# Scaling the down weights by the second gate on GpSimd instead of scaling the output on VectorE

## The chip, the cores and the metric

The kernel runs on the 8 cores of one Trainium2 chip, as one program on each core with its own share of the tokens. The metric is the device time in microseconds (us) of the slowest core. The cores do not talk to each other, so the slowest core's own program decides.

Each core has five engines that run their own instruction queues in order and wait for each other by semaphores: TensorE (PE; its weight loads are listed as PEld), VectorE (DVE), ScalarE (ACT), GpSimd (POOL) and SyncE (SP), which issues the transfers here.

## What is computed

One transformer block with adaptive normalisation: attention, then a mixture of 8 experts of which each token uses 2. The part that matters here is the last one, with the gates `ga` and `gb` taken from a modulation vector:

```python
    mod = (_silu(L0_c) @ L0_wmod).reshape(L0_c.shape[0], 6, 1, -1)
    sa, ca, ga, sb, cb, gb = (mod[:, 0], mod[:, 1], mod[:, 2], mod[:, 3], mod[:, 4], mod[:, 5])
    gb = (2 * (gb >= 0) - 1) * jnp.maximum(jnp.abs(gb), 0.25)
    ...
    h = _layernorm(x, axis=-1) * (1 + cb) + sb
    x = x + gb * _L0_ffn_ref(h, ...)

    # in _L0_ffn_ref, for token t and expert e
    glu = gate * jax.nn.sigmoid(gate * ALPHA)
    act = (up + 1.0) * glu
    expert_out = jnp.einsum('eti,eih->eth', act, down_proj) + down_proj_bias[:, None, :]
    out = jnp.einsum('te,eth->th', scores, expert_out)
```

Everything is float32. `gb` has one value per output column, so `gb * out` can be had by scaling the output, or by scaling the columns of `down_proj` and `down_proj_bias`.

## The kernel before

**Tiling.** There are 1024 tokens in 8 tiles of 128 (P). Each core computes keys and values for all tokens, but queries, attention output and experts for one tile of 128 tokens alone. D is 256, in two chunks of 128. The kernel is written by hand: one function per engine holds that engine's instructions in order, and every wait stands in the code. No planner or scheduler moves anything.

**Stages of one core.** (1) Loads, modulation vector, first normalisation, projections: about 0 to 27 us. (2) Attention scores, exponentials and values: about 27 to 67 us. During this stage GpSimd computes the gates (L376 to L384, into the tile `gates`, whose row 1 is `gb` on all 128 partitions), folds the first gate into `w_out` (L389) and then takes the low parts of the expert weights (L368: a difference of a raw weight tile and its rounded copy, 128x512, sixteen times). (3) Second normalisation, router and scores: about 68 to 75 us. The last GpSimd instruction of the kernel is the inverse deviation of this normalisation, at L325. (4) The experts: about 73 to 94 us. (5) The end: two VectorE instructions and the output transfer.

**The expert stage.** TensorE first does `gate_up(e)` for the experts 0 to 5 (each: a bias matmul at L1065 and six matmuls at L1096, L1097, L1101 into a PSUM bank). Then for e from 0 to 7 it does, in this order, `activation_rows(e)` (L1110: two transposes of expert e's activation), `gate_up(e + 6)` while there is one, for e = 0 the bias matmul with `b_down` (L1137), and `down(e - 1)` (L1119); `down(7)` ends it. All down matmuls add into one PSUM bank. A float32 matmul of the code is listed as two, so the trace counts four at L1119 per expert.

**ScalarE** takes for each expert the tanh of the gate half (L527) and the up half times half the score (L532), and copies the transposed activation out of PSUM (L539). **VectorE** does three instructions per expert, each of 256 elements per partition: `gated` (L793: the activation buffer in SBUF plus one, times the PSUM bank), and `product`, which is first a clamp of the up part in SBUF between two per-partition values (L801), and then, behind a semaphore on it, the minimum and product of two SBUF buffers (L805), which signals `act_ready` to TensorE. There are four activation buffers, and the tanh of expert e waits until the transposes of expert e - 4 are done.

**Names.** `w_down(e)` is expert e's down weights, 128x2x256, in the SBUF that held the modulation weights (`w_mod_b`, experts 0 to 3) and the first expert weights (`gu_first`, experts 4 to 7); `down_in` says that they have arrived. `b_down` is 8x256. `score_ready` counts the two score instructions of VectorE (L780, L781). `x1` is the residual that the output is added to, `out_sb` the tile that is stored; in the profile `out_sb` shows as `attn_raw`, `x1` as `x_sb`, and the activations and up parts as `probs`.

## Time and profile before

| | |
|---|---|
| time, median of 3 runs | 99.05 us (99.03 to 99.17) |
| the profiled execution | 98.94 us |
| its span on the slowest core (core 2) | 97.2 us; the other cores 94.3 to 96.7 us |
| TensorE busy | 82.9 us, 85% of the span |
| VectorE busy | 62.9 us, 65% |
| ScalarE busy | 48.6 us, 50% |
| GpSimd busy | 42.8 us, 44%; nothing after 70.2 us |
| chain of work that ended last | TensorE 67%, VectorE 11%, transfers 9%, ScalarE 7% |

A row of the timeline gives the start in us from the beginning of the span, the duration in us, the engine, the line of the kernel, the operation and its tiles as output<-inputs, the shapes, and how many instructions were merged into the row; in brackets stands how long the engine had been idle before it and what released it. A duration runs from the start of an instruction to its end and includes any time that it was held up after it started. Instructions of one engine overlap a little at their edges. A row without brackets followed the one before it with no noted idle time.

### The profile page before, as it was taken

Reading aid. Unit: us, or ns where it says so; the run is one execution under the profiler, and the core shown is the slowest. Engines: PE = TensorE matmul, PEld = TensorE weight load, DVE = VectorE, ACT = ScalarE, POOL = GpSimd, SP = SyncE. Lnnn points to the kernel's source line nnn. Section 1 sums busy time; section 2 is a strip of 40 time slices with the busy share of each in tenths; the row PEclk is TensorE's granted clock in tenths of the full one; section 3 lists DMA queues with packets and bytes.
Section 4 is the critical chain, followed back from the end, with each engine's and each line's share of the span. In section 5 each row is a group of like instructions: output and inputs, shape, how many; then the busy total and the mean of one; then the engine's idle time right before and its main releaser. Section 6 shows DMA issues by size and latency. Waiting matters only on the chain.

```text
span 97.2 us, 1621 instructions; the slowest of 8 cores (94.3 to 97.2 us)
## 1 busy us (share of the span) xinstructions
PE 82.9 (85%) x525; PEld 63.4 (65%) x525; DVE 62.9 (65%) x170; ACT 48.6 (50%) x108; POOL 42.8 (44%) x46
## 2 busy tenths in 40 slices
PE   0670399999997999999999999994999999999970
PEld 0660499797985988555644546462898878688850
DVE  0243635799989889879998374787469494446221
ACT  5000401545467889989676989620132643328310
POOL 7320320699200478999999869596200000000000
PEclk9999999999999999999999999999999999999999
DMA  2699999964997800697000000000000000000001
GB/s 51 110 79 240 376 200 296 350 258 118 354 320 199 331 3 3 236 341 293 0 0 0 0 7 0 0 3 0 0 7 0 0 0 0 3 0 0 0 0 54
DMA packets 2648, 10.28 MB, mean 106 GB/s; under 512 B 440, under 2 KB 704, under 8 KB 1744
## 3 DMA queue, kind: packets, MB, share of 16 engines
q1 hardware_dynamic: 2640, 10.18, 34.0%
q8 instruction: 4, 0.07, 0.3%
q14 instruction: 4, 0.03, 0.1%
HBM read 10.05 MB, written 0.13 MB: 105 GB/s over the span
## 4 chain that ended last, share of the span: by engine, by line
PE 67%; DVE 11%; DMA 9%; ACT 7%; issue 2%; SPq 1%; DVEq 0%
PE ps L956 9%; DMA w_mod_a<-in_wmod_a 9%; PE ps L971 9%; PE ps L1119 7%; PE ps L924 5%; PE ps L827 4%; PE ps L1096 4%; PE ps L1097 4%; PE ps L1101 4%; PE ps L867 3%; PE ps L857 3%; DVE neg_half L668 3%; PE ps L833 2%; PE ps L981 2%; ACT probs L475 2%; DVE qx L654 2%
## 5 line engine op out<-in xcount | busy, mean ns | idle before, releaser
L668 DVE TENSOR_REDUCE neg_half<-ps 128x1 f32<-128x512 f32 x32 | 20.4, 684 | 2.4 <-PE ps L924 2.2
L475 ACT ACTIVATE probs<-ps 128x512 f32<-128x512 f32 (+1 forms) x40 | 19.2, 521 | 3.4 <-PE ps L956 3.0
L956 PE MATMUL ps<-queries,keys 128*128 128x512 f32 (+1 forms) x40 | 15.3, 417 | 0.2 <-ACT probs L475 0.2
L368 POOL TENSOR_TENSOR queries<-early,gu_high 128x512 fp32r<-128x512 f32 x8 | 10.8, 1372 | 2.4 <-DVE gu_high L692 2.4
L924 PE MATMUL ps<-keys,queries 128*128 128x512 f32 x32 | 11.5, 421 | 0.3 <-ACT queries L438 0.3
L833 PE MATMUL ps<-first_sb 128*128 128x128 f32 x48 | 8.4, 333 | 3.3 <-DMA first_sb<-in_first 3.3
L956 PEld LDWEIGHTS ps<-queries,keys 128*128 128x128 f32 x40 | 7.3, 188 | 6.0 <-issue 2.5
L325 POOL TENSOR_TENSOR rstd<-var_eps,minus_half 128x2 f32<-128x2 f32 (+1 forms) x5 | 3.7, 735 | 14.9 <-DVE var_eps L571 14.9
L833 PEld LDWEIGHTS ps<-first_sb 128*128 128x128 f32 x48 | 7.8, 244 | 3.4 <-DMA first_sb<-in_first 3.3
L971 PE MATMUL ps<-probs,v_op 128*32 128x256 f32 x128 | 9.6, 389 | 0.0
L368 POOL TENSOR_TENSOR gu_low_own<-gu_first,gu_high 128x512 fp32r<-128x512 f32 x4 | 5.1, 1283 | 9.0 <-ACT gu_high L489 9.0
L827 PE MATMUL ps<-silu_rep,w_mod_a 128*128 128x1 f32 x16 | 3.5, 351 | 4.5 <-DMA w_mod_a<-in_wmod_a 4.5
L539 ACT COPY probs<-ps 128x256 f32<-128x256 f32 x8 | 3.0, 372 | 7.8 <-PE ps L1110 7.7
L793 DVE SCALAR_TENSOR_TENSOR probs<-probs,ps 128x256 f32<-128x256 f32 x8 | 3.3, 417 | 5.4 <-ACT probs L532 5.4
L827 PEld LDWEIGHTS ps<-silu_rep,w_mod_a 128*128 128x128 f32 x16 | 3.5, 330 | 4.8 <-issue 4.8
L411 ACT ACTIVATE early<-x_sb,minus_mean,rstd 128x256 f32<-128x256 f32 x4 | 2.4, 599 | 8.2 <-DVE minus_mean L588 8.2
L924 PEld LDWEIGHTS ps<-keys,queries 128*128 128x128 f32 x32 | 5.8, 188 | 1.0 <-issue 0.5
L1096 PE MATMUL ps<-gu_high,keys 128*128 128x512 f32 x16 | 6.4, 401 | 0.0
L692 DVE CAST gu_high<-early 128x512 fp32r<-128x512 f32 x8 | 5.5, 736 | 0.0
L564 DVE BATCH_NORM_STATS2 stats<-x_sb 128x6 f32<-128x256 f32 x8 | 3.0, 417 | 3.8 <-DMA x_sb<-in_x 3.8
L971 PEld LDWEIGHTS ps<-probs,v_op 128*32 128x32 f32 x128 | 2.8, 108 | 4.0 <-ACT probs L475 2.1
L867 PEld LDWEIGHTS ps<-w_qkv,early 128*128 128x128 f32 x32 | 4.5, 224 | 1.1 <-ACT early L418 0.6
(141 smaller groups left out, 175.3 us busy)
## 6 DMA issues: line engine op xcount, KB each, us to landing
early<-in_wgu SPq DMA_DIRECT2D x3, 1024.0 KB, 5.8
x_sb<-in_x SPq DMA_DIRECT2D x4, 256.0 KB, 8.1
w_mod_b<-in_wmod_b SPq DMA_DIRECT2D x1, 1024.0 KB, 11.1
gu_first<-in_wgu SPq DMA_DIRECT2D x1, 1024.0 KB, 13.1
w_mod_b<-in_wdown SPq DMA_DIRECT2D x1, 1024.0 KB, 5.9
gu_first<-in_wdown SPq DMA_DIRECT2D x1, 1024.0 KB, 7.3
w_mod_a<-in_wmod_a SPq DMA_DIRECT2D x1, 512.0 KB, 9.0
w_qkv<-in_wqkv SPq DMA_DIRECT2D x1, 384.0 KB, 8.0
```

What stands on the lines that cost most here:

```text
L368: nc.gpsimd.tensor_tensor(gu_low[e][:, c, :], w_gu[e // 2][:, e % 2, c, :], gu_high[:, e, c, :].bitcast(F32), ALU.subtract).then_inc(gu_lo, 1)
L475: nc.scalar.activation(probs[:, quad % PROB_BUFS, kt % 4, cols], ps[:, MAX_BANKS + n % SCORE_BANKS, cols], ACT.Exp, scale=1.0 / HD).then_i ...
L668: nc.vector.tensor_reduce(neg_half[:, n, half:half + 1], ps[:, at % MAX_BANKS, :], AXIS_X, ALU.max, negate=True).then_inc(max_done, 1)
L692: nc.vector.tensor_copy(gu_high[:, e, c, :], w_gu[e // 2][:, e % 2, c, :]).then_inc(gu_hi_dve, 1)
L827: last = nc.tensor.matmul(col, w[:, c, at:at + P], silu_rep[:, c, 0:1], start=(c == 0), stop=(c == C - 1))
L833: nc.tensor.matmul(ps[:, bank, 0:P], ident, ident, start=True, stop=True)
L867: last = nc.tensor.matmul(ps[:, 4 + half, at:at + 2 * KV], hT[:, c, t * P:(t + 1) * P], w_qkv[:, c, D:QKV], start=(c == 0), stop=(c == C - 1))
L924: nc.tensor.matmul(ps[:, at % MAX_BANKS, :], q_max[:, g, i, :], k_op[:, g // 2, half * BLK:(half + 1) * BLK], start=True, stop=True).then_ ...
L956: nc.tensor.matmul(ps[:, MAX_BANKS + n % SCORE_BANKS, cols], k_op[:, u // 2, kt * P:(kt + 1) * P], q_exp[:, u, heads, :].rearrange("p i t ...
L971: last = nc.tensor.matmul(ps[j * VW:(j + 1) * VW, 6, cols], v_op[:, 4 * part + j, u, :], probs[:, quad % PROB_BUFS, j, cols], start=(part ...
L1096: nc.tensor.matmul(ps[:, bank, :], h2_high[:, c, :], gu_high[:, e, c, :], start=False, stop=False)
L1119: last = nc.tensor.matmul(ps[:, 0, 0:D], actT[:, e % 2, c, :], w_down(e)[:, c, :], start=False, stop=(e == EXPERTS - 1 and c == IC - 1))
```

## The change

The multiply of the output by the second gate goes. In its place GpSimd, as the last thing in its queue, multiplies the bias rows `b_down` and then each expert's `w_down(e)`, in place, by `gates[:, 1, :]`. It starts when both score instructions are done (`score_ready` is 2) and the bias has arrived, and waits for each half of the down weights. `bdown_gated` and `down_gated` count what is scaled. TensorE's bias matmul waits for `bdown_gated` and each `down(e)` for `down_gated` instead of the arrival of the data. VectorE's last step is one addition of the PSUM bank and `x1`; its waits on `gates_ready` and on the multiply are gone with the multiply.

```diff
--- before.py
+++ after.py
@@ -232,7 +232,8 @@
         gu_hi, gu_hi_dve, gu_lo, h2_hi_act, h2_hi_dve, h2_lo = map(sem, ("gu_hi", "gu_hi_dve", "gu_lo", "h2_hi_act", "h2_hi_dve", "h2_lo"))
         gu_full, tanh_ready, up_scaled, glu_ready, up_ready, act_ready, aT_full, aT_ready = map(
             sem, ("gu_full", "tanh_ready", "up_scaled", "glu_ready", "up_ready", "act_ready", "aT_full", "aT_ready"))
-        down_done, out_gated, out_ready, bounds_ready = map(sem, ("down_done", "out_gated", "out_ready", "bounds_ready"))
+        down_done, out_ready, bounds_ready, down_gated, bdown_gated = map(
+            sem, ("down_done", "out_ready", "bounds_ready", "down_gated", "bdown_gated"))
 
 
         MISC = [("shift", 0, 0)]
@@ -396,6 +397,14 @@
                 gu_low_part(i)
 
             inverse_deviation(PAIRS, slice(KT, KT + 1))
+
+            pool.wait_ge(score_ready, 2)
+            pool.wait_ge(bdown_in, 16)
+            nc.gpsimd.tensor_tensor(b_down[:, :], b_down[:, :], gates[0:EXPERTS, 1, :], ALU.mult).then_inc(bdown_gated, 1)
+            for e in range(EXPERTS):
+                pool.wait_ge(down_in[e // (EXPERTS // 2)], 16)
+                nc.gpsimd.tensor_tensor(w_down(e), w_down(e), gates[:, 1:2, :].to_broadcast([P, IC, D]),
+                                        ALU.mult).then_inc(down_gated, 1)
 
         @block.scalar
         def _(act):
@@ -813,11 +822,8 @@
 
 
             dve.wait_ge(down_done, EXPERTS)
-            dve.wait_ge(gates_ready, 1)
-            nc.vector.tensor_tensor(out_sb, ps[:, 0, 0:D], gates[:, 1, :], ALU.mult).then_inc(out_gated, 1)
-            dve.wait_ge(out_gated, 1)
             dve.wait_ge(x1_ready, 1)
-            nc.vector.tensor_tensor(out_sb, out_sb, x1, ALU.add).then_inc(out_ready, 1)
+            nc.vector.tensor_tensor(out_sb, ps[:, 0, 0:D], x1, ALU.add).then_inc(out_ready, 1)
 
         @block.tensor
         def _(pe):
@@ -1113,7 +1119,7 @@
 
             def down(e):
 
-                pe.wait_ge(down_in[e // (EXPERTS // 2)], 16)
+                pe.wait_ge(down_gated, e + 1)
                 pe.wait_ge(aT_ready, e + 1)
                 for c in range(IC):
                     last = nc.tensor.matmul(ps[:, 0, 0:D], actT[:, e % 2, c, :], w_down(e)[:, c, :], start=False,
@@ -1132,7 +1138,7 @@
                 if e + GU_AHEAD < EXPERTS:
                     gate_up(e + GU_AHEAD)
                 if e == 0:
-                    pe.wait_ge(bdown_in, 16)
+                    pe.wait_ge(bdown_gated, 1)
                     pe.wait_ge(scoreT_ready, 1)
                     nc.tensor.matmul(ps[:, 0, 0:D], scoreT[:, :], b_down[:, :], start=True, stop=False)
                 if e:
```

GpSimd, the end of its queue, before (L368 are the low parts, L325 the inverse deviation):

```order
L368 TENSOR_TENSOR queries<-early,gu_high 128x512 [waits score_full,gu_hi_dve] x4
L368 TENSOR_TENSOR keys<-early,gu_high 128x512 [waits score_full,gu_hi_dve]
L368 TENSOR_TENSOR keys<-early,gu_high 128x512 [waits gu_hi_dve]
L325 TENSOR_TENSOR rstd<-var_eps,minus_half 128x1 [waits var_ready]
L81 UNCONDITIONAL_BRANCH
```

and now (L403 is the bias, L406 the weights):

```order
L369 TENSOR_TENSOR keys<-early,gu_high 128x512 [waits gu_hi_dve]
L326 TENSOR_TENSOR rstd<-var_eps,minus_half 128x1 [waits var_ready]
L403 TENSOR_TENSOR b_down<-b_down,gates 8x256 [waits bdown_in,score_ready]
L406 TENSOR_TENSOR w_mod_b<-w_mod_b,gates 128x512 [waits down_in0] x4
L406 TENSOR_TENSOR gu_first<-gu_first,gates 128x512 [waits down_in1] x4
L81 UNCONDITIONAL_BRANCH
```

Nothing ahead of the inverse deviation has moved; nine instructions follow it.

VectorE, the last expert and the end, before (L793 to L805 are the three steps of an expert, L817 and L820 the end):

```order
L793 SCALAR_TENSOR_TENSOR probs<-probs,ps 128x256 [waits up_scaled,tanh_ready]
L801 TENSOR_SCALAR probs<-probs,up_least,up_most 128x256
L805 SCALAR_TENSOR_TENSOR probs<-probs 128x256 [waits up_ready,glu_ready]
L817 TENSOR_TENSOR attn_raw<-ps,gates 128x256 [waits gates_ready,down_done]
L820 TENSOR_TENSOR attn_raw<-attn_raw,x_sb 128x256 [waits x1_ready,out_gated]
L81 UNCONDITIONAL_BRANCH
```

and now:

```order
L802 SCALAR_TENSOR_TENSOR probs<-probs,ps 128x256 [waits up_scaled,tanh_ready]
L810 TENSOR_SCALAR probs<-probs,up_least,up_most 128x256
L814 SCALAR_TENSOR_TENSOR probs<-probs 128x256 [waits up_ready,glu_ready]
L826 TENSOR_TENSOR attn_raw<-ps,x_sb 128x256 [waits x1_ready,down_done]
L81 UNCONDITIONAL_BRANCH
```

One instruction is gone; the three steps of an expert are the same, at lines that are 9 higher. On TensorE no instruction moves; only the semaphores of the bias matmul and of the down matmuls differ, as the diff shows.

## Rows read from the trace of the kernel before

**Rows 1.** Chain of work that ended last, its end: start us, us, what.

```profile
92.36 1.74 PE ps L1119 x8
...
94.13 0.43 DVE attn_raw L817
...
94.59 0.43 DVE attn_raw L820
```

**Rows 2.** Timeline of TensorE in the expert stage.

```profile
81.22 0.38 PE L1110 MATMUL ps<-first_sb,probs 128*128 128x128 f32 x2
...
83.78 0.44 PE L1110 MATMUL ps<-first_sb,probs 128*128 128x128 f32 x2
...
85.70 1.02 PE L1119 MATMUL ps<-w_mod_b,probs 128*128 128x256 f32 x4
...
86.56 0.38 PE L1110 MATMUL ps<-first_sb,probs 128*128 128x128 f32 x2
...
87.64 0.38 PE L1110 MATMUL ps<-first_sb,probs 128*128 128x128 f32 x2
...
91.98 0.38 PE L1110 MATMUL ps<-first_sb,probs 128*128 128x128 f32 x2
```

**Rows 3.** Timeline of VectorE from the scores to the last expert.

```profile
74.81 0.23 DVE L781 TENSOR_SCALAR half_score<-kept,kept_sum 128x8 f32<-128x8 f32 x1
...
76.94 0.41 DVE L801 TENSOR_SCALAR probs<-probs,up_least,up_most 128x256 f32<-128x256 f32 x1
...
77.46 0.42 DVE L805 SCALAR_TENSOR_TENSOR probs<-probs 128x256 f32<-128x256 f32 x1
...
78.64 0.42 DVE L805 SCALAR_TENSOR_TENSOR probs<-probs 128x256 f32<-128x256 f32 x1
...
88.10 0.42 DVE L793 SCALAR_TENSOR_TENSOR probs<-probs,ps 128x256 f32<-128x256 f32 x1 [1.44 <-ACT probs L532]
...
90.14 0.42 DVE L805 SCALAR_TENSOR_TENSOR probs<-probs 128x256 f32<-128x256 f32 x1
```

**Rows 4.** GpSimd groups by line and shape: count | busy us, mean ns | idle before.

```profile
L376 POOL TENSOR_SCALAR w_mod_a<-gates_raw 128x512 f32<-128x512 f32 x1 | 1.9, 1935 | 0.0
...
L389 POOL TENSOR_TENSOR w_out<-w_out,gates 128x256 f32<-128x256 f32 x2 | 1.4, 737 | 0.1
...
L379 POOL TENSOR_TENSOR w_mod_a<-gates_raw,w_mod_a 128x512 f32<-128x512 f32 x1 | 1.3, 1288 | 0.1
```

**Rows 5.** Timeline of VectorE and GpSimd: a release, and two neighbouring subtractions.

```profile
12.83 0.17 DVE L571 TENSOR_SCALAR var_eps<-mean_var 128x2 f32<-128x2 f32 x1
...
13.08 0.69 POOL L325 TENSOR_TENSOR rstd<-var_eps,minus_half 128x2 f32<-128x2 f32 x1 [2.14 <-DVE var_eps L571]
...
48.70 2.52 POOL L368 TENSOR_TENSOR gu_low_own<-early,gu_high 128x512 fp32r<-128x512 f32 x2
```

**Rows 6.** Timeline of GpSimd and VectorE, 57.7 to 60.7 us.

```profile
57.78 1.43 POOL L368 TENSOR_TENSOR queries<-early,gu_high 128x512 fp32r<-128x512 f32 x1 [0.96 <-DVE gu_high L692]
...
57.96 1.54 DVE L692 CAST gu_high<-early 128x512 fp32r<-128x512 f32 x1
...
59.18 1.48 POOL L368 TENSOR_TENSOR queries<-early,gu_high 128x512 fp32r<-128x512 f32 x1
```

**Rows 7.** Timeline of GpSimd and VectorE, 65.8 to 67.1 us.

```profile
65.79 1.26 POOL L368 TENSOR_TENSOR keys<-early,gu_high 128x512 fp32r<-128x512 f32 x1
65.85 1.28 DVE L681 TENSOR_TENSOR attn<-summed,rden 128x64 f32<-128x64 f32 x1
```

**Rows 8.** Timeline of GpSimd and VectorE, 18.7 to 20.7 us.

```profile
18.71 1.80 POOL L332 MEMSET qx<- 128x2048 f32 x1
...
18.88 1.78 DVE L575 TENSOR_SCALAR early<-x_sb,mean_var,rstd 128x256 f32<-128x256 f32 x1
```

**Rows 9.** Timeline of GpSimd and VectorE, 20.5 to 21.4 us.

```profile
20.49 0.88 POOL L336 TENSOR_SCALAR b_gu_raw<-b_gu_raw 40x256 f32<-40x256 f32 x1
...
20.58 0.40 DVE L625 TENSOR_TENSOR k_f<-ps,rows_all 128x256 f32<-128x256 f32 x1
```

## The prediction

> **What bounds the kernel now.** I read the cores first (all eight have the same shape; core 2 is the slowest, at 97.2 us), then the chain of work that ended last, then the timelines of TensorE, VectorE and GpSimd from 72 us on. The chain is TensorE's from 72.6 us to 94.10 us, without a gap, and then two VectorE instructions: L817 (0.43) and L820 (0.43), which starts 0.46 us behind L817 [rows 1]. In the expert stage TensorE alone sets the pace. Its rows carry no idle time; at expert e it transposes the activations (L1110) at 81.22, 83.78, 86.56, 87.64 and then every 1.09 us until 91.98 [rows 2]. VectorE delivers each expert's activation (end of L805) well ahead: the first at 77.46 + 0.42 = 77.88, the last at 90.14 + 0.42 = 90.56, 1.42 us before TensorE takes it at 91.98 [rows 2, 3]. Its three instructions for one expert repeat every 1.18 us (L805 at 77.46 and 78.64), and L793 of expert 6 is the last that waits for ScalarE, at 88.10 [rows 3]. GpSimd has nothing at all after 70.2 us in this profile.
>
> **What is removed.** The multiply L817. The addition then reads PSUM and x1 and takes its place; L817 reads PSUM too and took 0.43, L820 reads SBUF alone and took 0.43, so the form costs nothing. The end moves by the distance of the two starts: 94.59 - 94.13 = 0.46 us [rows 1]. The output transfer and what follows move with it. So far: -0.46.
>
> **What is added on GpSimd.** One multiply of 8x256 and eight of 128x512, back to back from the moment score_ready reaches 2, which is the end of L781: 74.81 + 0.23 = 75.04 [rows 3]. GpSimd starts 0.08 behind a VectorE result it waits for (12.83 + 0.17 = 13.00, start 13.08) [rows 5], so the queue opens at 75.12. The 8x256 multiply is taken like the 256-wide one of L389, 0.74 [rows 4]: done at 75.85. The 128x512 multiply is 1.29 (L379), but neighbours in the queue overlap slightly: two subtractions of that size took 2.52 together [rows 5], so 1.26 is my pitch; 1.29 is the dear end, and the two-operation L376 at 1.94 the far bound [rows 4], as the repeated gate row as second operand has no row of its own. If nothing disturbed it, GpSimd would be done at 75.85 + 8 x 1.26 = 85.9.
>
> **TensorE's new waits.** b_down is scaled at 75.85, before the transposes at 81.22 behind which its matmul stands. down(0) runs after gate_up(7), at 85.70, and its weights are scaled at about 77.1; the last down runs after the transposes at 91.98 [rows 2], its weights at about 86.6 (below). All covered by 5 us or more.
>
> **What the added work does to VectorE: the term that decides.** VectorE and GpSimd hold each other up, and the rows show who wins. L681, with two SBUF inputs, took 1.28 for 64 elements a partition, where L805 takes 0.42 for 256: it started 0.06 after a GpSimd subtraction and ended 0.08 after it (65.79 + 1.26 = 67.05; 65.85 + 1.28 = 67.13) [rows 7]. L575, a tensor_scalar from SBUF to SBUF with two pointers like L801, was held by a memset from 18.88 to 20.66, 0.15 after its end [rows 8]. L625, with one input in PSUM and one in SBUF like L793, took 0.40 in the middle of a GpSimd instruction: not held [rows 9]. And they alternate: the cast of 57.96 waited for the subtraction that ended at 59.21, then ran ahead of the next one, which had started at 59.18 and took 1.48 [rows 6]. The GpSimd side pays too: the subtractions end at 59.21 and 60.66, 1.45 apart instead of 1.26, so 0.19; the first of them, started while a cast ran, took 1.43 instead of 1.29, so 0.14 [rows 4, 6]. I take 0.17.
>
> The Trainium skill, page "SBUF — State Buffer", section "Who interferes with whom", says the same as a rule: one exclusive lock, held for a whole instruction, that two-port copies and tensor_scalars need against any GpSimd work, and two-SBUF-input instructions against GpSimd reads. By that rule L793 stays free; these rows agree.
>
> So L801 and L805 are both held, L793 is not. Since L805 waits for L801 by semaphore (0.10 behind its end), GpSimd gets the port between them, and an expert on VectorE costs two multiplies: 2 x 1.26 + 0.04 for letting L801 pass (streams half as long as the cast; ends 0.15 after the release) + 0.17 for L805 (ends 0.28 after it, as the cast did) = 2.73. From the first: multiply 0 ends at 75.85 + 1.26 = 77.11; L801 of expert 0 stands in the queue since 76.94 [rows 3], so it goes first; multiply 1 ends at 77.11 + 1.26 + 0.04 = 78.41, L805 of expert 0 at 78.69. Then 81.42, 84.15 and 86.88 for experts 1 to 3. TensorE wants them at 81.22, 83.78, 86.56, 87.64 [rows 2], so none is late. The eighth multiply ends at 86.60, and VectorE is alone again: 86.88 + 4 x 1.18 = 91.6 for expert 7, plus 0.1 to TensorE = 91.7. TensorE wants it at 91.98. Of 1.42 us of cover 0.26 is left (1.06 lost to the lock, 0.1 for the signal), and none of the loss shows. ScalarE's inputs are there (L793 of expert 6 would start at 89.1, and they were ready at 88.10 [rows 3]).
>
> **If L801 loses the first handover** (76.94 is only 0.17 before the release), it runs after multiply 1 and each expert comes one multiply later: L805 at 79.95, 82.68, 85.41; the last multiply ends at 86.56, L801 of expert 3 at 86.71 and its L805 0.53 later, 87.24; expert 7 at 91.98, at TensorE 92.08, 0.10 late. Then the sum is -0.36. I take the first, since the cast in [rows 6] that had queued earlier went first.
>
> **Sum.** Profiled execution: 98.94 us (span 97.2 and 1.7 around it); 98.94 - 0.46 = 98.48. The median of the runs is 0.11 above it: 98.59, with 98.69 for the lost handover. I forecast **98.6**. No row offers a gain beyond 0.46: GpSimd's own work is off the chain, so less of it gains nothing; 98.45 allows for the spread of runs.
>
> **Rival 1: nothing left.** If letting L801 pass costs 0.17 like the cast (+0.13, four times) and each multiply 1.29 instead of 1.26 (+0.24 over eight), the cover of 0.26 is overrun by 0.50, and the gain is gone: 98.94 + 0.04, or 99.1 at the median. With the lost handover as well: 0.10 + 0.24 + 3 x 0.13 = 0.73 late, 99.3. For it: the cover is thin, and no row shows a tensor_scalar letting GpSimd pass. Chance 0.19.
>
> The Trainium skill, page "Perfetto Trace Analysis", section "Optimizing Scalar/DVE Operations", warns that moving operations between VectorE and GpSimd might not help, because they share a port; taken as a forecast it is this rival, and nothing in the trace excludes it.
>
> **Rival 2, slower: the gated step L793 is held too.** Its output and one input lie in SBUF. Then an expert costs three multiplies and 0.38, 4.16 us: L805 at 80.12, 84.28 and, the last multiply being over at 86.86, 87.5, 88.7 and so on to 93.46. TensorE starts the last transposes at 93.56 instead of 91.98, 1.58 late: -0.46 + 1.58 = +1.12, 100.2 us. It decides as soon as expert 7 comes 0.72 us later than worked out. The same end is reached by a dearer multiply: 0.72 / 8 = 0.09 more, 1.35 each, is break-even, and L376's 1.94 would give 8 x 0.65 = 5.2 - 0.26 - 0.46 = +4.5, 103.5. Against: [rows 9], and L379's operand has the same width and type. Chance 0.14 together.
>
> **Rival 3: the change does not do what it says**, TensorE waits for scaled weights. down(0) has 8.6 us of cover; down(7) would need multiplies of over 2.0 us, more than the dearest row. Chance 0.03.
>
> **Numbers.** The forecast, with both handovers, holds 0.60; 0.04 more lies between it and 98.85. About 0.2%, 0.2 us, is what a measurement of this kernel tells from no change. Faster: 0.64; same: 0.19; slower: 0.17, rivals 2 and 3. The range from 98.45 to 99.3 takes in rival 1 with both its dear terms and leaves rivals 2 and 3 out.
>
> **What the profile after would show.** One VectorE instruction between TensorE's last matmul and the output, 0.43 long. GpSimd busy from 75.1 to about 86.6, nine instructions, pitch 1.26 to 1.45. L801 and L805 of experts 0 to 3 at up to 1.5 us each and of experts 4 to 7 at 0.41; the VectorE step that was L793 unchanged at 0.42. VectorE's last L805 ending near 91.6, TensorE's last transposes still 17.2 us behind the start of the step that signals the score (91.98 - 74.81 before). If TensorE shows an idle gap before L1110, its length is what the lock gave back; if the gap stands before the down matmuls, rival 3 holds. I am wrong if the GpSimd pitch is above 1.35 or three multiplies pass per expert.

## The result, and the profile after

| | before | after |
|---|---|---|
| time, median | 99.11 us (99.03 to 99.18) | 108.21 us (106.6 to 108.65) |
| ratio | | 1.083, 95% interval 1.052 to 1.114 |
| profiled execution, its span | 98.94, 97.2 us (core 2) | 108.65, 106.9 us (core 7) |

Ratios are of fast runs alone (after: 106.6 and 108.01 us) and medians of all runs; the profiled execution after is one of the two slow ones, so what is read from it is set beside a fast one in the first experiment.

The forecast was 98.6 us, in a range up to 99.3. The changed kernel is 8 to 9 us slower.

The profile's page shows the loss in two rows: the slices of the granted clock, four of which fall to 6 and 5 tenths near the end, and, among the groups of instructions, one new costly row. It is a VectorE instruction on eight numbers per partition, the last of the four small ones that spread the scores; it stood at L785 before and took 0.23 us (the last line here is from the timeline before):

```profile
PEclk9999999999999999999999999999999965559999
...
L794 DVE TENSOR_SCALAR up_most<-kept,kept_sum 128x8 f32<-128x8 f32 x1 | 10.7, 10656 | 0.0
...
75.08 0.23 DVE L785 TENSOR_SCALAR up_most<-kept,kept_sum 128x8 f32<-128x8 f32 x1
```

GpSimd behaves as forecast in itself: the multiplies take 1.27 (experts 0 to 3) and 1.25 us (4 to 7) each, and none is slowed. The timelines of VectorE and GpSimd on core 7 (start, us, engine, line; answering to [rows 3] and to the empty end of GpSimd's queue before) show what that row is:

```profile
74.98 0.23 DVE L790 TENSOR_SCALAR half_score<-kept,kept_sum 128x8 f32<-128x8 f32 x1
...
75.25 10.66 DVE L794 TENSOR_SCALAR up_most<-kept,kept_sum 128x8 f32<-128x8 f32 x1
85.82 0.41 DVE L802 SCALAR_TENSOR_TENSOR probs<-probs,ps 128x256 f32<-128x256 f32 x1
...
86.66 0.43 DVE L814 SCALAR_TENSOR_TENSOR probs<-probs 128x256 f32<-128x256 f32 x1
...
104.28 0.42 DVE L826 TENSOR_TENSOR attn_raw<-ps,x_sb 128x256 f32<-128x256 f32 x1 [3.56 <-PE ps L1125]
...
75.29 0.73 POOL L403 TENSOR_TENSOR b_down<-b_down,gates 8x256 f32<-8x256 f32 x1 [4.94 <-DVE half_score L790]
75.99 5.00 POOL L406 TENSOR_TENSOR w_mod_b<-w_mod_b,gates 128x512 f32<-128x512 f32 x4
80.96 4.92 POOL L406 TENSOR_TENSOR gu_first<-gu_first,gates 128x512 f32<-128x512 f32 x4
```

`up_most` (L794) started at 75.25, 0.04 us before GpSimd's first multiply, and ended at 85.91, 0.03 us after the end of the ninth (80.96 + 4.92 = 85.88). It did not wait for one multiply but for all nine: VectorE was locked out. Once they are over, the steps of each expert take 0.40 to 0.43, as before. TensorE's timeline answers to [rows 2]; brackets give its idle time:

```profile
80.95 0.62 PE L1107 MATMUL ps<-gu_high,keys 128*128 128x512 f32 x2
87.14 0.69 PE L1116 MATMUL ps<-first_sb,probs 128*128 128x128 f32 x2 [5.57 <-DVE probs L814]
...
88.05 0.63 PE L1102 MATMUL ps<-gu_high,keys 128*128 128x512 f32 x1
...
91.89 0.69 PE L1116 MATMUL ps<-first_sb,probs 128*128 128x128 f32 x2
...
96.72 0.38 PE L1116 MATMUL ps<-first_sb,probs 128*128 128x128 f32 x2
```

The windows of core 7, columns as their head says, show a second loss behind the first:

```profile
core 7: us, PE busy (x) PEld busy (x) DVE busy (x) ACT busy (x) POOL busy (x), PEclk, DMA share, GB/s
74.00:81.60 7.60, 7.57 (x34) 5.71 (x32) 7.46 (x8) 3.13 (x9) 6.31 (x6) 1.00 0.00 0
81.60:87.10 5.50, 0.00 (x0) 0.00 (x0) 5.40 (x5) 0.00 (x0) 4.27 (x4) 0.91 0.00 0
87.10:91.90 4.80, 4.76 (x12) 2.98 (x12) 4.31 (x12) 1.02 (x3) 0.00 (x0) 0.50 0.00 0
91.90:96.70 4.80, 4.80 (x14) 3.86 (x14) 1.17 (x3) 1.02 (x3) 0.00 (x0) 0.54 0.00 2
96.70:104.20 7.50, 7.50 (x41) 6.20 (x39) 2.25 (x6) 3.54 (x10) 0.00 (x0) 1.00 0.00 0
```

TensorE stood for 5.6 us. In the next 9.6 us it was granted 0.50 and 0.54 of its clock (column PEclk), so it ran nearly all of that time at the lower of its two levels, 1.2 instead of 2.4 GHz. One matmul of gate_up now takes 0.63 (L1102, 88.05), where two together took 0.62 ahead of the gap (80.95) and one alone 0.39 to 0.40; the two transposes take 0.69 and, with the clock back, 0.38 (96.72).

**The account.** From 98.94 to 108.65 us, stretch by stretch (core 2 before, core 7 after):

- Everything ahead of the second score step: 74.98 - 74.81 = +0.17.
- From the start of that step to the first transposes: 87.14 - 74.98 = 12.16 us, before 81.22 - 74.81 = 6.41 [rows 2, 3]: +5.75, the lockout.
- From there to the third transposes: 96.72 - 87.14 = 9.58, before 86.56 - 81.22 = 5.34: +4.24, the clock.
- From there to the start of VectorE's final step: 104.28 - 96.72 = 7.56, before 94.13 - 86.56 = 7.57 [rows 1, 2]: -0.01.
- One final instruction instead of two: -0.46.

The sum is +9.69, against 108.65 - 98.94 = 9.71.

The lockout is the same on all eight cores: the second stretch took 12.16 to 12.21 us (before 6.41 to 6.44). The clock's share is not: the third stretch took 9.21 to 9.66 us on four cores and 6.77 to 7.33 on the other four (before 5.30 to 5.34). On core 0 (span 103.0) it was 92.87 - 86.10 = 6.77, +1.43, with a granted clock of 0.50 up to 89.0 us and of 0.97 from there. The slowest core sets the time. That would also explain why the runs scatter by 2 us where the kernel before scatters by 0.15, but only one execution after was profiled.

### The profile page after: what moved, and what is told of

Read it like the earlier page. It is cut to its first block, busy times and chain, and to the rows that moved or that the text cites. A ratio compares the mean times of both kernels' runs of the same rounds, so it can differ in the third digit from the quotient of the medians.

```text
span 106.9 us, 1629 instructions; the slowest of 8 cores (103.0 to 106.9 us)
## 1 busy us (share of the span) xinstructions
PE 86.6 (81%) x525; PEld 65.4 (61%) x525; DVE 72.6 (68%) x169; ACT 48.6 (45%) x108; POOL 53.3 (50%) x55
## 4 chain that ended last, share of the span: by engine, by line
PE 53%; DVE 17%; issue 10%; DMA 9%; ACT 6%; SPq 1%; POOL 1%; DVEq 0%
DMA w_mod_a<-in_wmod_a 9%; PE ps L962 9%; PE ps L977 8%; PE ps L1125 7%; PE ps L833 4%; PE ps L930 4%; DVE neg_half L677 3%; PE ps L1116 2%; PE ps L863 2%; PE ps L839 2%; PE ps L987 2%; ACT probs L484 2%; DVE qx L663 2%; PE ps L1071 2%; PE ps L949 2%
## 5 line engine op out<-in xcount | busy, mean ns | idle before, releaser
L794 DVE TENSOR_SCALAR up_most<-kept,kept_sum 128x8 f32<-128x8 f32 x1 | 10.7, 10656 | 0.0
L1116 PE MATMUL ps<-first_sb,probs 128*128 128x128 f32 x16 | 3.7, 316 | 5.6 <-DVE probs L814 5.6
L1102 PE MATMUL ps<-gu_high,keys 128*128 128x512 f32 x16 | 7.3, 459 | 0.0
L802 DVE SCALAR_TENSOR_TENSOR probs<-probs,ps 128x256 f32<-128x256 f32 x8 | 3.3, 416 | 5.2 <-ACT probs L541 5.2
L1116 PEld LDWEIGHTS ps<-first_sb,probs 128*128 128x128 f32 x16 | 2.3, 156 | 7.3 <-DVE probs L814 6.6
```

Source lines behind the costliest of these rows:

```text
L794: nc.vector.tensor_scalar(up_most[:, :], kept[:, :], kept_sum[:, :], 0.5 * (1.0 + LIMIT), ALU.mult, ALU.mult).then_inc(bounds_ready, 1)
L1102: nc.tensor.matmul(ps[:, bank, :], h2_high[:, c, :], gu_high[:, e, c, :], start=False, stop=False)
L1116: last = nc.tensor.transpose(ps[:, 7, c * P:(c + 1) * P], act_sb[:, e % EXPERT_BUFS, c * P:(c + 1) * P], ident)
```

## The experiments

Edits are against the changed kernel; `...` marks lines left out. In each experiment the kernel before was measured too, on the same chip; "before" beside a time in us means that one. Where no interval stands beside it, a variant's time is of one or two executions.

### When and how long VectorE is locked out

**Start 0.3 us later**, so that `up_most` is over when the multiplies begin.

```diff
-            pool.wait_ge(score_ready, 2)
+            pool.wait_ge(bounds_ready, 2)
```

> GpSimd's nine multiplies start on bounds_ready 2, that is after the fourth small VectorE instruction (up_most), about 0.3 us later than in the changed kernel. Nothing else differs. Theory A (starvation: while GpSimd has further multiplies ready in its queue, a VectorE instruction that it holds gets no turn at all): up_most takes 0.23, but the first clamp (L810) is now held from 76.9 to about 86.2, 9 us, TensorE's gap before the first transposes is 5 to 6 us, the time stays at 106 to 109 us. Theory B (a coincidence of two starts 0.04 us apart made up_most lose, otherwise the two take turns as the casts and subtractions of the kernel before do): clamps and products of experts 0 to 3 take up to 1.5 us each, no gap on TensorE, 98.5 to 99.4 us.

Measured: 107.73 us, before 98.81, ratio 1.084 (1.076 to 1.092). This is theory A. `up_most` takes 0.23 and the next instruction of its kind, the clamp of expert 0, is held in its place; the gated step ahead of it, with one input in PSUM, is not. The last multiply ends at 80.40 + 4.91 = 85.31, the clamp at 76.29 + 9.17 = 85.46:

```profile
75.95 0.42 DVE L802 SCALAR_TENSOR_TENSOR probs<-probs,ps 128x256 f32<-128x256 f32 x1 [1.31 <-ACT probs L541]
76.29 9.17 DVE L810 TENSOR_SCALAR probs<-probs,up_least,up_most 128x256 f32<-128x256 f32 x1
...
75.41 5.02 POOL L406 TENSOR_TENSOR w_mod_b<-w_mod_b,gates 128x512 f32<-128x512 f32 x4
80.40 4.91 POOL L406 TENSOR_TENSOR gu_first<-gu_first,gates 128x512 f32<-128x512 f32 x4
...
86.05 0.69 PE L1116 MATMUL ps<-first_sb,probs 128*128 128x128 f32 x2 [5.32 <-DVE probs L814]
...
95.20 0.38 PE L1116 MATMUL ps<-first_sb,probs 128*128 128x128 f32 x2
```

The clock's part shows here too: from the first to the third transposes 95.20 - 86.05 = 9.15 us on this core and 9.05 on one other; on the remaining six 6.71 to 7.04.

**Half the queue.** The loop scales four experts; the other weights stay unscaled.

```diff
-            for e in range(EXPERTS):
+            for e in range(EXPERTS // 2):
...
-                pe.wait_ge(down_gated, e + 1)
+                pe.wait_ge(down_gated, min(e + 1, EXPERTS // 2))
+                pe.wait_ge(down_in[e // (EXPERTS // 2)], 16)
```

> GpSimd scales the bias and the weights of experts 0 to 3 only; the weights of experts 4 to 7 stay unscaled (that part of the computation is left out). The queue is 0.73 + 4 x 1.26 = 5.8 us instead of 10.8. Theory A: up_most is held for the whole shorter queue, 75.25 to 81.0, about 5.8 us; the first product is ready at about 82.2, TensorE waits some 1 us before its first transposes and its clock does not fall for long; about 99.5 to 101 us. Theory B: up_most is held by a number of multiplies that has nothing to do with the length of the queue; if it is held by the first contact, for as long as GpSimd is busy, B predicts the same here, so this run measures the size and e1 decides the cause.

Measured: 99.91 us (one run), before 98.81. The hold is the length of the queue: 5.78 us for five multiplies, 10.66 for nine. TensorE waits 0.69 us, and its granted clock behind that gap is 1.00 on all cores. The first transposes come 82.61 - 75.34 = 7.27 us after the second score step, +0.86 against before, and the stretch behind them takes 5.39, +0.05. So this run costs about 1 us and not half of 9: most of the hold is covered, and only what goes beyond the cover is paid, with the clock on top where the gap is long.

```profile
75.61 5.78 DVE L794 TENSOR_SCALAR up_most<-kept,kept_sum 128x8 f32<-128x8 f32 x1
...
82.61 0.44 PE L1116 MATMUL ps<-first_sb,probs 128*128 128x128 f32 x2 [0.69 <-DVE probs L814]
```

**Start at the first product**, to see whether an instruction with two SBUF inputs fares as the clamp does.

```diff
-            pool.wait_ge(score_ready, 2)
+            pool.wait_ge(up_ready, 1)
```

> The multiplies start on up_ready 1, when the first clamp (L810) is done, about 2.3 us later than in the changed kernel. The first VectorE instruction to meet them is the product (L814), which reads two SBUF tiles at one element per cycle, and not a tensor_scalar. If the starvation takes every held instruction, this product is held for the whole queue, 77.5 to 88, some 10.5 us, and the time is 1 to 3 us above that of e1. If it takes only instructions of the clamp's kind (the kernel before shows a two-input instruction passing between neighbours at 49.3 us), the product is held for one multiply, 0.7 to 1.5 us, and the next clamp (expert 1) for the rest, about 9 us; about the same total.

Measured: 109.05 us, before 98.82. The instruction with two SBUF inputs is held for the whole queue, as the clamp is:

```profile
76.72 10.81 DVE L814 SCALAR_TENSOR_TENSOR probs<-probs 128x256 f32<-128x256 f32 x1
...
76.69 0.73 POOL L403 TENSOR_TENSOR b_down<-b_down,gates 8x256 f32<-8x256 f32 x1 [7.28 <-DVE probs L810]
77.39 4.98 POOL L406 TENSOR_TENSOR w_mod_b<-w_mod_b,gates 128x512 f32<-128x512 f32 x4
82.33 4.91 POOL L406 TENSOR_TENSOR gu_first<-gu_first,gates 128x512 f32<-128x512 f32 x4
```

### What lets VectorE in

**A wait of each multiply on the one before it.**

```diff
             for e in range(EXPERTS):
                 pool.wait_ge(down_in[e // (EXPERTS // 2)], 16)
+                pool.wait_ge(down_gated, e) if e else pool.wait_ge(bdown_gated, 1)
```

> Each multiply waits on the semaphore of the one before it, so that GpSimd finishes each and starts the next with a gap of some 0.07 us, as L379 to L384 have it in the kernel before. Theory A: the gaps let VectorE in: up_most is held for one multiply (0.7 us), the clamps and products for one each, and the schedule is the one predicted plus 8 x 0.07: 98.6 to 99.6 us. If GpSimd's request is renewed before VectorE's is served even then, the hold stays at 10 us or more and the time at 107 to 109 us.

> e3_own_wait again, with rounds. It is the schedule that the prediction worked out for the changed kernel (one VectorE instruction between two multiplies), with 0.13 us more per multiply for the wait. In its profile the last product came 0.64 us behind TensorE's pace. Expected against before: -0.46 + 0.6, within 0.3% of before.

Measured: 99.30 us in one run, before 98.81; measured again, 99.21 (ten runs), before 99.10, ratio 1.002 (1.000 to 1.004). The order of work is the one that the prediction worked out for the changed kernel, with the waits added. In the first of the two runs, shown below, products end at 79.12, 81.98, 84.83, 87.68, 2.86 apart (forecast 2.73). GpSimd stands for 0.14 us ahead of each multiply, and the multiplies follow each other at about 1.43 us. The last product ends at 92.56, and TensorE's last transposes start at 92.62: 17.69 after the score step, against 17.17 before. These 0.52 us take back the 0.46 gained.

```profile
79.37 1.05 DVE L811 TENSOR_SCALAR probs<-probs,up_least,up_most 128x256 f32<-128x256 f32 x1
80.52 1.46 DVE L815 SCALAR_TENSOR_TENSOR probs<-probs 128x256 f32<-128x256 f32 x1
...
92.14 0.42 DVE L815 SCALAR_TENSOR_TENSOR probs<-probs 128x256 f32<-128x256 f32 x1
...
76.11 5.59 POOL L407 TENSOR_TENSOR w_mod_b<-w_mod_b,gates 128x512 f32<-128x512 f32 x4
...
92.62 0.44 PE L1117 MATMUL ps<-first_sb,probs 128*128 128x128 f32 x2
```

**Multiplies spread out.** The bias and expert 0 go ahead of the inverse deviation, where GpSimd idles; the weights of expert e wait for VectorE's activation e, so that no two of them stand one behind the other.

```diff
+            def gate_down(e): (the loop's body)
+            (bias multiply and gate_down(0) here)
             inverse_deviation(PAIRS, slice(KT, KT + 1))
-            pool.wait_ge(score_ready, 2)
-            (bias multiply)
-            for e in range(EXPERTS):
+            for e in range(1, EXPERTS):
+                pool.wait_ge(act_ready, e + 1)
+                gate_down(e)
```

> The same nine multiplies at other times: the bias and the weights of expert 0 ahead of the inverse deviation (GpSimd is idle there from 67.0 to 69.6 us), then the weights of expert e only after VectorE has delivered the activation e (act_ready e+1), so that no two multiplies stand back to back behind each other. Both theories: a clamp or product is held by one multiply at most (up to 1.3 us), experts 1 to 3 lose about 1 us each of 6 us of cover, experts 4 to 6 fall into VectorE's own waits of 1.3 to 1.4 us. Nothing of it on the path: 98.94 - 0.46, 98.6 us at the median. If the early pair delays the inverse deviation, up to 0.2 more.

> e4_paced again, with five rounds, beside e3b on one chip. The full gain of the removed multiply, -0.46 us, a ratio of 0.995.

Measured: 98.52 us, before 98.81, ratio 0.994 (0.990 to 0.998); measured again, 98.72 (six runs), before 99.10, ratio 0.995 (0.993 to 0.997). This version is a little faster than the kernel before, and the size fits the 0.46 us that the removed multiply is worth (0.46 / 99.1 = 0.0046). Each clamp is held by one multiply at most (up to 1.28 us), and TensorE never waits in the expert stage; from the score step to the final step it is 93.62 - 74.28 = 19.34, before 19.32.

```profile
80.69 1.29 POOL L401 TENSOR_TENSOR w_mod_b<-w_mod_b,gates 128x512 f32<-128x512 f32 x1 [0.76 <-DVE probs L818]
...
80.85 1.27 DVE L814 TENSOR_SCALAR probs<-probs,up_least,up_most 128x256 f32<-128x256 f32 x1
82.23 0.42 DVE L818 SCALAR_TENSOR_TENSOR probs<-probs 128x256 f32<-128x256 f32 x1
...
93.62 0.42 DVE L830 TENSOR_TENSOR attn_raw<-ps,x_sb 128x256 f32<-128x256 f32 x1 [2.72 <-PE ps L1129]
```

**The removed part alone.** No multiply on GpSimd; the second gate is left out.

```diff
-            (the nine multiplies, their waits and semaphores)
```

> The final multiply is gone and nothing takes its place on GpSimd: the second gate is left out of the computation. This is the removed part of the change alone. All theories: -0.46 us against before, 98.4 us here (before 98.8 on this chip), and the ceiling for any placement of the nine multiplies.

Measured: 98.57 us, before 98.90, ratio 0.998 (0.994 to 1.001). The interval holds both 0.995 and no change, so the time does not decide; in the trace the final step starts 94.31 - 75.00 = 19.31 after the score step (before 19.32) and is one instruction.

### What the clock cost

**Small matmuls in the gap**, 48 and then 24 calls.

```diff
+            keep_warm(7, 48)        # second run: keep_warm(7, 24)
             for e in range(EXPERTS):
                 activation_rows(e)
```

> The changed kernel with 48 more small matmuls of TensorE (128 columns, into a free part of bank 7) in front of the first transposes, that is in the gap in which it waits for VectorE: 48 x 0.11 = 5.3 us of the 5.6. If the second part of the loss (the two gate_up and the bias matmul behind the gap take 9.6 us instead of 5.3 at a granted clock of 0.50 to 0.54) comes from the clock alone, that part goes: 108.2 - 4.2 = about 104 us, with granted clock 1.0 behind the gap. If it comes from something else, the time stays above 107.

> As e9_kept_warm with half the small matmuls: each float32 matmul turned out to be two rows, so that the 48 took 10.9 us instead of the 5.3 reckoned and overran the gap by 4.7; 24 take 5.4 us and end just before the first activation is there. The clock stays up (granted 1.0 behind the gap, as e9 showed), so the stretch from the first transposes to the third takes 5.3 us and not 9.6: 108.2 - 4.2 = 104 us. If the clock had nothing to do with it: 108.

Measured: 109.21 us with 48, before 98.82; the calls are two rows each, took 10.88 us and overran the gap, which is why the expected 104 was missed. But the stretch from the first to the third transposes was 97.12 - 91.78 = 5.34, as in the kernel before. With 24: 104.75 us, before 98.90, ratio 1.062 (1.057 to 1.067); the stretch 92.71 - 87.31 = 5.40 at a clock of 1.00, and no core's was above 5.40. So with the clock kept up the changed kernel loses 104.75 - 98.90 = 5.85 us, the lockout less the 0.46 gained. The clock makes up the rest: 2.1 us by the two ratios (1.083 and 1.062), 3.5 by the two medians.

```profile
81.57 5.52 PE L839 MATMUL ps<-first_sb 128*128 128x128 f32 x48
87.31 0.44 PE L1116 MATMUL ps<-first_sb,probs 128*128 128x128 f32 x2 [0.23 <-DVE probs L814]
...
92.71 0.38 PE L1116 MATMUL ps<-first_sb,probs 128*128 128x128 f32 x2
...
86.50:92.00 5.50, 5.27 (x27) 3.85 (x26) 4.98 (x14) 2.05 (x6) 0.00 (x0) 1.00 0.00 0
```

### Why the kernel before shows turns

[Rows 6] show a cast of VectorE passing between two subtractions of GpSimd that follow each other without a gap. Eight runs went after what is different here. The first four change the multiplies themselves; all four start on `bounds_ready`, as the first experiment does, and are to be compared with it.

A second, satisfied wait on each multiply:

```diff
+                pool.wait_ge(score_full, 1)
```

> As e1_after_bounds (multiplies start on bounds_ready 2), but every multiply of weights carries a second wait, on a semaphore that was satisfied long before, as the subtractions of the kernel before carry two. The question left by e1 is why a cast got its turn between two subtractions and a clamp gets none between two multiplies. Theory W (a second wait makes GpSimd's sequencer let go between two instructions, even if nothing has to be waited for): the pitch grows from 1.25 to about 1.26 or more and the clamps are held for one multiply each; 98.5 to 99.4 us. Theory O (it has to do with the operations or their operands): the first clamp is held for 9 us as in e1; 107 to 108 us.

A full tile as second operand:

```diff
-                ... gates[:, 1:2, :].to_broadcast([P, IC, D])
+                ... gate_mag[:, :, :]       # filled with two copies of the gate row before
```

> As e1_after_bounds, but the gate row is first copied twice into a 128x512 tile, so the multiplies read two full tiles instead of a tile and a repeated row. Theory O in the form that the repeated operand keeps the port: clamps are held for one multiply each, 98.5 to 99.4 us. Theory W, and starvation by any queue without gaps: the first clamp is held for 9 us, 107 to 108 us.

Another output tile, and in the next run subtractions with an fp32r output:

```diff
-                nc.gpsimd.tensor_tensor(w_down(e), w_down(e), ..., ALU.mult)
+                nc.gpsimd.tensor_tensor(scratch[:, e, :, :], w_down(e), ..., ALU.mult)       # then F32R, ALU.subtract
```

> As e1_after_bounds, but the eight multiplies write a tile of their own instead of the weights (the scaled weights are not used, so the second gate is applied to the bias alone). Theory P (a multiply in place keeps the port for its successor, since input and output are the same tile): the clamps get their turn after one multiply each, 98.5 to 99.4 us. Theory Q (any queue of ready GpSimd instructions does): the first clamp is held for 9 us, 107 to 108 us.

> As e12_other_tile, with subtractions that write fp32r, the form of L368 in the kernel before; the second gate is applied to the bias alone. Theory Q: the first clamp is held for 9 us here too, 107 to 108 us, and the casts of the kernel before got their turn for another reason than the form of the GpSimd instruction. Theory F (the form decides: subtractions with a rounded output let VectorE in, multiplies don't): held for one instruction each, 98.5 to 99.4 us.

Measured: 108.11, 107.59, 107.78 and 107.82 us, before 98.8 to 98.9. The first clamp is held for 9.20, 9.22, 9.17 and 9.20 us, as in the first experiment (9.17). None of the four matters. (The last two runs leave the scaled weights unused, so the second gate is applied to the bias alone.)

Then the moment at which the later multiplies become ready:

```diff
# all on bounds_ready for the start, as in the first experiment
+                if e: pool.wait_ge(glu_ready, 1)                        # late release
+                if e % 2: pool.wait_ge(glu_ready, (e + 1) // 2)         # alternating release
+                elif e:   pool.wait_ge(up_ready, e // 2)
```

> As e1_after_bounds, but the second and all later multiplies of weights wait for glu_ready 1, the end of VectorE's first gated step, which comes some 0.08 us after the first clamp (L811 here) has started, and 0.3 us before the first multiply of weights ends. GpSimd so still runs without a gap; only the moment at which the later multiplies become ready moves from before the clamp's request to behind it. Theory S (first come, first served: what GpSimd's sequencer could hand over before VectorE's request goes first, however many instructions it is; this is why the casts of the kernel before got in, as the next subtraction waited for a cast that ended after the last cast had started): the first clamp is held for one multiply at most (about 0.5 us), the product behind it is then held for the remaining seven, about 9 us; 107 to 108 us. Theory Q (a queue without gaps never lets VectorE in): the first clamp itself is held for 9 us.

> As e14_late_release, but the multiplies become ready one at a time: 1, 3, 5, 7 with the gated step of experts 0, 1, 2, 3 and 2, 4, 6 with the clamp of experts 0, 1, 2. Theory S: the first clamp passes after one multiply (0.5 us); its end makes multiply 2 ready about 0.1 us before the product asks, so the product is held by two multiplies, about 2.5 us; from then on an expert costs two multiplies plus the passages, about 3 us, and no VectorE instruction is held for more than two multiplies; 98.6 to 100.5 us. Theory Q: if gaps do not occur, the first clamp is held for several multiplies.

Measured: 108.37 and 99.92 us, before 99.10. "First come, first served" falls: with the late release the clamp asked at 77.07, the later multiplies became ready at 77.16, and it was held for 9.17 us all the same. With the alternating release the first clamp was held over two multiplies that ran without a gap (76.57, 2.53) and got its turn when GpSimd stood for 0.23 us; but from 81.3 us on GpSimd again runs without a gap, and every clamp and product passes after one:

```profile
76.57 2.53 POOL L410 TENSOR_TENSOR w_mod_b<-w_mod_b,gates 128x512 f32<-128x512 f32 x2
...
81.32 1.39 POOL L410 TENSOR_TENSOR w_mod_b<-w_mod_b,gates 128x512 f32<-128x512 f32 x1 [0.69 <-DVE probs L806]
82.67 5.46 POOL L410 TENSOR_TENSOR gu_first<-gu_first,gates 128x512 f32<-128x512 f32 x4
...
81.67 1.32 DVE L818 SCALAR_TENSOR_TENSOR probs<-probs 128x256 f32<-128x256 f32 x1
...
83.24 1.04 DVE L814 TENSOR_SCALAR probs<-probs,up_least,up_most 128x256 f32<-128x256 f32 x1
```

What these two passing cases share is that GpSimd itself had to wait as a run of its instructions began: 1.39 for the multiply of 81.32 instead of 1.28, as 1.43 in [rows 6]. So that was tried alone, and then together with a release of the rest after the first has started:

```diff
-            pool.wait_ge(score_ready, 2)
+            pool.wait_ge(glu_ready, 1)           # e16: start while the first clamp runs

# e17: bias ahead of the inverse deviation, and
+            for e in range(EXPERTS):
+                pool.wait_ge(up_ready if e else glu_ready, 1)
```

> As e1_after_bounds, but the nine multiplies, all of them ready at once, start on glu_ready 1: GpSimd's first one starts about 0.16 us after the first clamp has started, so that for once GpSimd has to wait for VectorE. In e8 they started 0.08 us after the clamp's end, met nothing, and the product behind it was held for the whole queue. Theory T (who waits first decides: where a GpSimd instruction had to wait for VectorE when it started, the two take turns from then on, as in e15 from 81.3 us and as the casts of the kernel before do at 57.8 and 63.0 us; where GpSimd found the port free, its queue keeps it): the first multiply takes about 0.1 us more than 0.73, clamps and products of experts 0 to 3 are held for one multiply each, and the time is 98.9 to 100 us. Theory Q: the product of expert 0 is held for the queue of 10.8 us, 108 to 110 us.

> The bias is scaled ahead of the inverse deviation. The first multiply of weights waits for glu_ready 1, so that it starts while the first clamp runs and is itself held (as in e16); the other seven wait for up_ready 1, the end of that clamp, which comes about 0.3 us after the first multiply has started (as in the second half of e15). e16 had the first condition without the second and gave no turn; e14 had the second without the first and gave none. Theory U (both are needed, and each time anew): the product of expert 0 is held for one multiply, about 1.4 us, and the clamp of expert 1, behind which all multiplies are ready, for the remaining seven, about 8.5 us; 107 to 109 us. Theory V (both once, and the turns go on): no instruction is held for more than 1.5 us, 98.7 to 99.8 us. If the product is held for the whole queue, 10 us, neither condition is what matters.

Measured: e16 109.38 us, before 98.88, ratio 1.106 (1.095 to 1.117); the bias multiply was held (0.84), and still the product waited until all nine were over, 10.60 us. e17 99.12 us, before 98.49, one run each: the turns go on through all eight multiplies, though seven of them became ready at once.

```profile
77.44 0.84 POOL L403 TENSOR_TENSOR b_down<-b_down,gates 8x256 f32<-8x256 f32 x1 [6.94 <-DVE probs L802]
...
77.80 10.60 DVE L814 SCALAR_TENSOR_TENSOR probs<-probs 128x256 f32<-128x256 f32 x1
```

```profile
77.14 5.57 POOL L401 TENSOR_TENSOR w_mod_b<-w_mod_b,gates 128x512 f32<-128x512 f32 x4 [6.95 <-DVE probs L805]
82.67 5.45 POOL L401 TENSOR_TENSOR gu_first<-gu_first,gates 128x512 f32<-128x512 f32 x4
...
77.48 1.33 DVE L817 SCALAR_TENSOR_TENSOR probs<-probs 128x256 f32<-128x256 f32 x1
...
79.07 1.05 DVE L813 TENSOR_SCALAR probs<-probs,up_least,up_most 128x256 f32<-128x256 f32 x1
80.22 1.33 DVE L817 SCALAR_TENSOR_TENSOR probs<-probs 128x256 f32<-128x256 f32 x1
...
85.68 1.31 DVE L817 SCALAR_TENSOR_TENSOR probs<-probs 128x256 f32<-128x256 f32 x1
```

The products of e17 end at 78.81, 81.55, 84.27 and 86.99, 2.73 apart on average. The prediction had 2.73. So its rows were read rightly for the state that they show, and these multiplies are in that state only if it is set up. The forecast of 98.6 is not confirmed by it: the eight multiplies start at 77.14 instead of 75.99, the last of them still holds the clamp of expert 4, and VectorE's final step starts 0.62 us later behind the score step than before (19.94 against 19.32). No run took turns from the start of the changed kernel without added waits. Which circumstance sets it up stays open: e14 and e16 each lack one of the two that e17 has, but in e16 the first instruction is also another one, the 8x256 bias multiply. A passage of L681 at 49.3 us in the kernel before (0.73 for 64 elements, between two subtractions neither of which was held) fits neither. No experiment here tells these apart.

## Why the prediction was wrong

- **What bounds the kernel, and the removed multiply: right.** From the start of the first final instruction the kernel before needed 3.02 to 3.04 us to the end of the span, the runs with one final instruction 2.55 to 2.60 on nearly every core, and the version that hides the rest has a gain of that size (0.995, 0.993 to 0.997).
- **The multiplies' own cost: right.** 0.73 for the bias, 1.25 to 1.28 each, all done 85.88 - 74.98 = 10.90 us after the start of the second score step, where 85.9 - 74.81 = 11.1 was worked out without disturbance. With disturbance the forecast was 86.6, 0.7 later; VectorE disturbed nothing.
- **Who is held: right.** The clamp and the product are, the gated step is not (0.42 at 75.95 in the first experiment, in the middle of a multiply). Rival 2's mechanism did not occur, so that the kernel came out slower bears out no rival: none of them, up to 103.5 us, has a hold of more than one multiply at a time.
- **How long: wrong, and this is the step that failed.** "And they alternate" rested on one pair of subtractions in [rows 6]. In the changed kernel the hold is the whole queue, 10.66 us instead of one multiply at a time. The first product is then ready 87.09 - 74.98 = 12.11 us after the score step instead of 77.88 - 74.81 = 3.07. Of these 9.04 us the cover of the first expert (81.22 - 77.88 = 3.34 in the rows) takes 3.34, and TensorE waits for the other 5.7.
- **The first instruction to meet the queue** was taken to be the clamp at 76.94. It was `up_most`, which starts 0.04 us before the first multiply. The prediction left the four small tensor_scalars out; the first experiment shows that this cost 0.25 us and not the result (the first product ends 87.09 - 74.98 = 12.11 us after the score step here, and 86.00 - 74.14 = 11.86 there).
- **The clock: missing.** A gap of TensorE was priced at its length. The stretch behind it took 4.24 us more on the slowest core and 1.43 on core 0; in the median of the runs the clock cost 2 to 3.5.
- **TensorE's new waits: right.** No down matmul waited for its weights (rival 3).
- **Rival 1**, the cover overrun, did not occur here either. In size it is near the run with a wait on each multiply (99.21, where the rival said 99.1), but there the added waits use up the cover and not the terms that the rival names.

The Trainium skill, page "SBUF — State Buffer", section "Who interferes with whom", says that whoever issues first gets the shared port pair for its whole instruction and the other is blocked until then. The trace agrees on the kinds of instruction that are held (L810 9.17 us, L814 10.81 us, L802 never) and differs on how long: L794 was held for nine instructions, 10.66 us, although it started 0.04 us before the first of them.

## What to carry to other kernels

Before work moves to GpSimd beside VectorE, ask what VectorE does there with SBUF alone. Take the length of the whole unbroken GpSimd queue as the hold to be reckoned with, and not that of one instruction, unless a trace of that very queue shows turns. Break such a queue: a wait of each multiply on the one before left GpSimd standing for 0.14 us each time and gave VectorE its turn, with holds of at most 1.46 us. Better still, spread the instructions, each behind a VectorE result of its own, so that the cover takes up each hold (ratio 0.995 here). And price a gap of TensorE with the stretch behind it, which may run at half the clock.

## What was not expected of the hardware

- A VectorE instruction of 8 elements per partition can take 10.66 us: while GpSimd instructions followed each other at 1.25 us it got no turn. So it was in this kernel and in ten variants of it (the instruction held took 9.17 to 10.81 us), and for 5.78 us in the variant with half the queue.
- With a certain start of the queue the two take turns at every boundary, 2.73 us per pair of multiplies (e17), and keep to it for the rest of the queue. What selects this is open.
- A gap of 5.6 us on TensorE was followed by 9.6 us at 0.50 to 0.54 of the clock on the slowest core and by a shorter stretch on others of the same run (2.9 us at 0.50 on core 0); a gap of 0.69 us was followed by none (clock 1.00 behind it on every core).
